# A wait for landing at every fourth indirect DMA in the scatter and gather of a mixture of experts

### What is the reference?

```python
def _L0_ffn_ref(hidden_states, gate_w, gate_bias, Wg, Wu, Wd, Sg, Su, Sd):
    x = hidden_states.reshape(B * S, H)
    rw = _route(x, gate_w, gate_bias)          # 8 of 64 experts for each token
    expert_out = jax.vmap(lambda gw_, uw_, dw_: _mlp(x, gw_, uw_, dw_))(Wg, Wu, Wd)
    routed = jnp.einsum('eth,te->th', expert_out, rw)
    shared = _mlp(x, Sg, Su, Sd)
    out = (routed + shared).reshape(B, S, H)
...
x = _layernorm(x + _L0_attn_ref(x, ...))
x = _layernorm(x + _L0_ffn_ref(x, ...))
x = _layernorm(x + _L1_attn_ref(x, ...))
x = _layernorm(x + _L1_ffn_ref(x, ...))
```

### Which lines change?

In the scatter of half 1, the first four DMAs of a tile still go out without a wait, but the fifth now waits until all four have landed; the sixth to eighth then go out without a wait. Before, the fifth waited for the first, the sixth for the second, and so on. The wait for all eight at the end of the tile stays. The gathers of half 0 are changed in the same way. The scatter of half 0 and the gathers of half 1 keep their waits.

```diff
+            def scattered(n):
+
+                for r in range(FLYING):
+                    pool.wait_ge(s_sc[1][r], 16 * n)
+
...
-                        if n >= FLYING and (f == 0 or k >= FLYING):
+                        if f == 0 and n >= FLYING:
                             pool.wait_ge(s_sc[f][n % FLYING], 16 * (n // FLYING))
+                        if f == 1 and k == FLYING:
+                            scattered(n // FLYING)
                         pool.indirect_dma_start(out=xd[f], ...
                     if f == 1:
-                        for r in range(FLYING):
-                            pool.wait_ge(s_sc[f][r], 16 * (TOP_K // FLYING) * (t - FIRST[f] + 1))
+                        scattered(TOP_K // FLYING * (t - FIRST[f] + 1))
...
+            def gathered(n):
+
+                for r in range(FLYING):
+                    pool.wait_ge(g_in[r], 16 * n)
+
             def bring(f, t, slot):
 
                 for k in range(TOP_K):
-                    if k >= FLYING:
+                    if k >= FLYING and f == 1:
                         pool.wait_ge(g_in[k % FLYING], 16 * (TOP_K // FLYING * t + k // FLYING))
+                    elif k == FLYING:
+                        gathered(TOP_K // FLYING * t + 1)
                     pool.indirect_dma_start(out=slot[:, k], ...
-                for r in range(FLYING):
-                    pool.wait_ge(g_in[r], 16 * (TOP_K // FLYING) * (t + 1))
+                gathered(TOP_K // FLYING * (t + 1))
                 pool.sem_inc(rows_back, 1)
```

### What did one profiled run look like?

The page is one execution under the profiler, slowest core; times in us unless marked ns, Lnnn a source line. Parts: engine busy times, 40 slices in busy tenths (PEclk is TensorE's granted clock), DMA queues, the critical chain, the costliest instruction groups (busy, mean ns, idle before and its releaser), DMA issues.

```text
span 795.0 us, 12474 instructions
## 1 busy us (share of the span) xinstructions
PE 582.7 (73%) x3462; PEld 342.9 (43%) x3463; DVE 512.2 (64%) x1199; ACT 381.9 (48%) x858; POOL 312.6 (39%) x337
## 2 busy tenths in 40 slices
PE   1841940029999999998746879786987999858885
PEld 0330630029898998997501222221322332324443
DVE  7489791016565666776548589774966686197775
ACT  1400410006565666664501557463755677657773
POOL 7220577775655436536634631452016100020001
PEclk9975875559999999999955799895979899999998
DMA  6998711136776767766451243114203210000000
GB/s 208 383 344 252 282 44 50 53 116 177 201 201 196 203 177 207 205 185 166 125 131 57 71 122 92 29 54 114 59 1 84 61 32 1 1 0 1 14 15 27
DMA packets 102593, 94.23 MB, mean 119 GB/s; under 512 B 11740, under 2 KB 87612, under 8 KB 102332
## 3 DMA queue, kind: packets, MB, share of 16 engines
q1 hardware_dynamic: 94362, 76.96, 32.8%
q0 software_dynamic: 8192, 16.79, 7.1%
HBM read 46.02 MB, written 47.24 MB: 117 GB/s over the span
## 4 chain that ended last, share of the span: by engine, by line
PE 49%; DVE 20%; issue 9%; POOL 8%; DMA 7%; ACT 4%; SPq 2%; POOLq 0%; DVEq 0%; ACTq 0%
PE ps L1237 9%; DVE mx L986 7%; PE ps L1253 7%; POOL xd L437 7%; PE ps L1352 6%; PE ps L1362 6%; PE ps L1491 5%; PE ps L1342 4%; PE ps L1232 4%; PE ps L1245 3%; DMA xd<-xt,idx 3%; DVE tmp L965 2%; DMA arena<-scr 2%; SPq L258 2%; DVE st L692 2%
## 5 line engine op out<-in xcount | busy, mean ns | idle before, releaser
L599 ACT ACTIVATE big<-ps 128x512 f32<-128x512 f32 x256 | 140.5, 596 | 125.8 <-PE ps L1352 124.9
L986 DVE TENSOR_REDUCE mx<-ps 128x2 f32<-128x1024 f32 x128 | 153.6, 1218 | 67.0 <-PE ps L1342 66.3
L437 POOL DMA_INDIRECT xd<-xt,idx x128 | 128.7, 1005 | 87.0 <-issue 61.0
L390 POOL TENSOR_SCALAR rstd<-mv 128x4 f32<-128x4 f32 x20 | 4.6, 229 | 267.0 <-DVE mv L695 267.0
L1352 PE MATMUL ps<-arena 75*128 75x512 bf16 (+1 forms) x256 | 95.6, 416 | 18.5 <-SPq L273 12.7
L1342 PE MATMUL ps<-arena 72*128 72x512 bf16 (+1 forms) x256 | 90.4, 433 | 25.1 <-DVE mx L986 13.4
L544 ACT ACTIVATE sg<-ps 128x176 f32<-128x176 f32 x128 | 40.6, 317 | 136.2 <-PE ps L1237 136.2
L895 DVE COPY xbT<-ps 128x256 f32<-128x256 f32 x128 | 53.8, 420 | 80.0 <-PE ps L1232 76.2
L1237 PE MATMUL ps<-arena,xbT 128*128 x512 | 100.3, 319 | 4.1 <-DVE xbT L895 3.9
L1232 PE MATMUL ps<-idf,big 128*128 128x128 f32 x256 | 51.0, 281 | 68.8 <-DMA big<-xd 62.4
L452 POOL DMA_INDIRECT big<-od,idx x80 | 76.9, 962 | 59.5 <-issue 25.8
(11 more groups left out here) (201 smaller groups left out, 844.1 us busy)
## 6 DMA issues: line engine op xcount, KB each, us to landing
xd<-zeros SPq DMA_DIRECT2D x2, 8192.0 KB, 44.4
big<-xd SPq DMA_DIRECT2D x64, 256.0 KB, 3.2
od<-big SPq DMA_DIRECT2D x64, 256.0 KB
arena<-scr SPq DMA_DIRECT2D x96, 96.0 KB
arena<-w_gu SPq DMA_DIRECT2D x1, 5632.0 KB
scr<-places SPq DMA_DIRECT2D x32, 128.0 KB, 2.4
arena<-w_d SPq DMA_DIRECT2D x1, 2816.0 KB
xd<-xt,idx POOLq DMA_INDIRECT x128, 2.2
```

The costliest lines, as they stand in the source:

```text
L437: pool.indirect_dma_start(out=xd[f], out_offset=bass.IndirectOffsetOnAxis(ap=idx[:, t, k:k + 1], axis=0), in_=xt[:, t], in_offset=None).th ...
L599: act.activation(ering[:, HG * (mt % 2) + h], ps[:, 4 + h % 2, :], ACT.Exp, scale=SCALE).then_inc(exp_ready, 1)
L986: v.tensor_reduce(mx[:, k, TB * h + 2 * a:TB * h + 2 * a + 2], ps[:, 2 * a:2 * a + 2, :], AX_X, ALU.max).then_inc(s1_free, 1)
```

### What were the times without the change?

| | before |
|---|---|
| median of 3 runs | 790.9 us (790.59 to 798.09) |
| profiled execution | 796.81 us, span 795.0 us |
| TensorE (PE) busy | 582.7 us (73%) |
| VectorE (DVE) busy | 512.2 us (64%) |
| ScalarE (ACT) busy | 381.9 us (48%) |
| GpSimd (POOL) busy | 312.6 us (39%) |
| scatter, 128 indirect DMAs | 128.7 us busy, 1005 ns each, 2.2 us to landing |
| gather, 128 indirect DMAs | 123.8 us busy |

### Did it help?

New time over old: 1.0377, so slower.

The kernel became slower: 824.67 us median (820.41 to 830.22) against 795.39 us for the kernel before in the same series, ratio 1.0377 (95% interval 1.0338 to 1.0416), that is 30.0 us (26.9 to 33.1) of 795.39; the two medians differ by 29.3 us. The forecast was 815 us (807 to 822) on a base of 790.9: the right direction, too small a size, and a base that more runs put 4.5 us higher.

What follows compares the result with a forecast made beforehand. Compute engines pace the expert loops, about 12.9 us a body, with no slack left in the second scatter. Sum: 790.9 + 16.5 (stall) + 6.5 (gathers) = 814 us, plus 1 us for restart: 815 us, range 807 to 822.

Steps and rivals of the forecast that it cites:

- One more landing wait a tile, 2.5 us, eight times: Second scatter: a full wait mid-tile of 2.8 us replaces 0.30 us, so eight tiles cost 20 us, ending near 291.3 us.
- The stall ahead of body 8: Expert loops: body 8's first load waits for the later scatter end; 3.4 us is absorbed, the loops stall some 16.5 us.
- slower restart: Expert loops after they have stood still for the scatter: 1 us added to the sum.
- The gathers gain a lead: Gathers start about 12.5 us later, the loop 16.5 us; tiles of 15.3 us against 12.9 us bodies use it up by body 13.
- What the gathers cost, 6.5 us: Gathers' tile 5 already holds body 15 up by some 4 us; its own longer gather adds 2.5 us.
- Attention follows and shifts as a whole: Attention, after the expert loops: moves later as one piece; no size of its own in the sum.

### Why the forecast had the direction right and the size too small

**The main cause.** GpSimd's stream of indirect DMAs paces the kernel twice while the expert loops run, and every tile of the two parts that were changed got one more wait for landing. With the wait in the scatter alone the kernel took 819.41 us against 795.33 us; with the wait in the gathers alone it took 807.83 us against 795.33 us; with the scatter's wait moved to the middle of the tile, not added, it took 798.22 us against 795.33 us, ratio 1.0002 (0.9967 to 1.0037). Both parts count, and each loses time in its own stretch: the scatter between bodies 7 and 8 (32.20 us in place of 12.98 us), the gathers between bodies 8 and 15 (106.23 us in place of 93.34 us). With both parts, body 8 comes 19.2 us late and bodies 10 to 15 lose 11.6 us more.

**One more landing wait a tile, 2.5 us, eight times: right.** The forecast took 2.8 us in place of 0.30 us from the waits at the tiles' ends, which it gave as 2.78 to 3.20 us. Its rows show two of these eight ends; all eight took 1.81 to 3.25 us, 2.66 us in the mean, so the figure holds although the span was too narrow. The new waits took 2.75 us in the mean, and the scatter ended at 292.09 us where 291.3 us was forecast. The Trainium skill's page "DMA: Bandwidth & Descriptors", section "Anatomy of one DMA — SWDGE (gpsimd) path", states a fixed cost of about 2.0 us for such a DMA, most of it the receipt of the last write. The trace before agrees on the size: 2.2 us in the median from issue to landing for the scatter. How much of that is the receipt no run here shows.

**The stall ahead of body 8: right in its mechanism, a little short.** Body 8 is the first that needs the second scatter. The forecast let 3.4 us of the scatter's delay be absorbed and put the stall at 16.5 us. It added 1 us for a slower restart and gave no row for that. The first pair of body 8 was copied at 295.56 us in place of 278.10 us, 17.5 us later, and one pair later VectorE's work in body 8 was 19.2 us late (300.22 in place of 281.04 us). The restart cost 1.7 us (19.2 less 17.5): the same work took longer behind the stall, at a lower granted clock. Four windows of the trace after, ahead of the stall, in it and behind it, with their length in us, the engines' busy us and instructions, and the granted clock (PEclk):

```profile
262.00:276.00 14.00, 12.50 (x96) 11.69 (x96) 7.71 (x20) 8.19 (x25) 6.79 (x7) 1.00 0.44 123
276.00:294.80 18.80, 0.00 (x0) 0.00 (x0) 0.00 (x0) 0.00 (x0) 9.73 (x11) 0.58 0.18 59
294.80:300.00 5.20, 5.17 (x24) 4.98 (x24) 1.23 (x4) 1.47 (x5) 0.00 (x0) 0.55 0.70 201
300.00:306.00 6.00, 6.00 (x51) 5.91 (x50) 4.10 (x11) 3.99 (x13) 0.61 (x1) 1.00 0.51 145
```

TensorE (first column of busy time; the granted clock is the third figure from the end) has nothing to do for 18.8 us, restarts at a mean granted clock of 0.55, mostly the 1.2 GHz level, and is back at 1.00, the 2.4 GHz level, from 300 us. The second pair of body 8 followed the first by 2.88 us (295.56 to 298.44); before, by 1.73 us (278.10 to 279.83).

**"The gathers gain a lead": wrong, and this is the step that failed.** The forecast let the gathers start 12.5 us later and the loop 16.5 us, so that the first gathered tiles had 4 us in hand, and it put the loss of the bodies that use them at nothing until that lead was gone, by body 13. It gave no working for the 12.5 us. The gathers wait for the last stores of body 7, so for such a lead body 7's results would have to be finished while body 8 still waits for its load. Half of them were, and were only held back by SyncE; the last two quads were not. For each pair TensorE first transposes that pair's rows, and only behind that come the gate products of the pair before, the transposes of the one before that, and the down products of the pair three back. When the transposes of body 8's first pair wait for their load, the last products of body 7 wait behind them. The chain of waits after shows it, in order of time (start us, us, what):

```profile
292.11 2.68 DMA big<-xd
...
294.83 0.69 PE ps L1244 x2
295.52 1.17 PE ps L1249 x4
296.69 0.43 PE ps L1257 x2
297.12 0.85 PE ps L1265 x4
...
300.50 0.60 PE ps L1249 x4
...
301.31 0.46 PE ps L1265 x4
...
301.80 0.39 ACT big L567
...
302.20 2.33 DMA od<-big
...
304.60 0.80 issue
305.39 0.99 POOL big L465
```

Body 8's load (big from xd) releases TensorE's transposes (L1244). The down products of body 7's last pairs (L1265) come behind the transposes of body 8's first three pairs; the last of them, copied out by ScalarE, releases the last store of body 7 (od from big, at 302.20 us), and that releases the first gather. So the gathers start 19.2 us late (305.39 in place of 286.18 us), exactly as late as body 8. With the wait in the scatter alone both were 17.6 us late. The stall gives the gathers nothing. The chain also shows the restart: four gate products (L1249) take 1.17 us at first and 0.60 us at 300.50 us.

**What the gathers cost, 6.5 us: too small.** Before, GpSimd had gathered the first tile and began the second at 299.04 us, 4.7 us ahead of VectorE's first copy in body 10, which uses the first tile. After, it began the second tile at 322.28 us, 0.6 us ahead of that copy. The copies, before and then after:

```profile
303.71 0.42 DVE L895 COPY xbT<-ps 128x256 f32<-128x256 f32 x1 [0.72 <-PE ps L1232]
```

```profile
322.83 0.42 DVE L907 COPY xbT<-ps 128x256 f32<-128x256 f32 x1 [0.70 <-PE ps L1244]
```

From there on the gathers set the pace. The first four gathered tiles took 16.9, 16.6, 15.0 and 15.5 us (16.0 us in the mean, where 15.3 us was forecast), against bodies of 12.9 us. The bodies from 10 to 15 follow each other by 14.57, 15.43, 15.04, 15.57 and 18.46 us, where before it was 13.02, 12.84, 12.92, 12.77 and 15.92 us: 11.6 us in all. VectorE's copies of the transposed rows, 300 to 440 us, before and then after (busy us, mean ns, idle before and its releasers), have the wait for gathered rows as POOLq:

```profile
L895 DVE COPY xbT<-ps 128x256 f32<-128x256 f32 x50 | 21.0, 419 | 9.3 <-PE ps L1232 5.7 <-POOLq L456 3.4
```

```profile
L907 DVE COPY xbT<-ps 128x256 f32<-128x256 f32 x62 | 26.0, 420 | 23.0 <-POOLq L468 14.6 <-PE ps L1244 8.3
```

From 3.4 us to 14.6 us: 11.2 us of waiting for rows, the size of the loss between bodies 8 and 15. With the wait in the gathers alone that loss was 12.9 us, so it does not hang on the stall.

The forecast's 6.5 us were also put together wrongly. They are 4 us by which the sixth tile, gathered late, already held body 15 up, and 2.5 us for its own longer gather. The second part came out: body 15 followed after 18.46 us in place of 15.92 us. The first part is a wait of the kernel before (3.4 us in its trace), so the time before holds it already and it can't be lost once more. What bodies 11 to 14 lost, 9.1 us, the forecast had at nothing. That its term is only 5.1 us short is luck: the 4 us counted twice hide part of the gap.

**Attention follows and shifts as a whole: right, as far as the traces tell.** Attention's first row maximum came 30.5 us later (438.51 against 408.03), and bodies 8 and 15 give 19.2 and 11.6 us of it. From there to the end single executions differ by up to 4 us even where nothing was lost, so the 3.5 us by which the kernel after is longer there can't be put down to the change.

**The sum.** Forecast 16.5, 1 and 6.5 us, 24 us; in the traces 17.5, 1.7 and 11.6 us, 30.8 us; by the times 30.0 us (26.9 to 33.1). The gathers are 5.1 us of the missing 6.8 us. On top of that the sum stood on a median of three runs, 790.9 us, where ten runs gave 795.39 us. Of the 9.7 us between 815 us and 824.67 us, 4.5 us are this base; the range was too narrow to hold both.

**What stays open.** The scatter's wait alone cost 24.3 us and the gathers' wait alone 11.1 us, 35.4 us together, and both at once 30.0 us. The three intervals are wide enough for them to be plain sums, but the times don't prove it. The traces come nearer to a sum: at attention's start 17.0 and 10.1 us, 27.1 us together, against 30.5 us. Of the 24.3 us of the scatter's wait alone, its trace shows 17.0 us up to attention; where the rest is lost stays open.

### What carries over to other kernels?

A queue that just keeps pace with the loop beside it has no slack to give: look at what the last wait releases (here the scatter's end at 271.38 us and the next load at 271.40 us) and count how many full landing waits a change adds, since each full wait here took 2 to 4 us. When a software-pipelined loop stalls at its input, the results of the pairs ahead of the stall stay in the pipeline as well, so whoever consumes them is delayed by the whole stall; don't credit him with a lead before the program order of the engines says that those results can leave. A producer that is slower than its consumer loses the difference at every turn as soon as its lead is gone (here 1.6 to 2.8 us a body). And a wait that the time before already holds can't be added to it again.

### What did the runs show of the hardware that was not expected?

After 18.8 us without a product TensorE restarted at a mean granted clock of 0.55 over 5.2 us, and a pair of blocks took 2.88 us in place of 1.73 us; before the stall (262 to 276 us) the granted clock was 1.00. And the waits in the scatter of the kernel before that slide along with the issues had next to nothing to do: an indirect DMA is issued every 1.26 us and lands 2.2 us after its issue (median), so the one four places back, issued 5.0 us earlier, has nearly always landed. Without these waits and without the wait at the tile's end, but with one full wait in the middle of the tile, the kernel took 798.22 us against 795.33 us, a ratio of 1.0002 (0.9967 to 1.0037), so no difference was seen.
